# A selective scan's step on VectorE in four instructions, and GpSimd's product in one

## The edit

The product and the scan of a step become one instruction for each channel tile, in the order product 0, product 1, scan 0, scan 1. The semaphores `dA_ok`, `dbu_ok` and `scanned` count tiles in place of steps, and so do the waits on them. GpSimd's two products with C become one instruction over both tiles, with the row broadcast, and `c_mul` counts steps.

```diff
@@ gpsimd, unit
-                pool.wait_ge(scanned, STEPS * i + s + 1)
+                pool.wait_ge(scanned, GT * (STEPS * i + s + 1))
                 t = st[s % SLOTS]
-                for e in range(GT):
-                    nc.gpsimd.tensor_tensor(t[:, e, :], t[:, e, :], Cs[:, s % ROWS, :],
-                                            ALU.mult).then_inc(c_mul, 1)
+                row = Cs[:, s % ROWS, :].unsqueeze(1).broadcast_to([P, GT, T])
+                nc.gpsimd.tensor_tensor(t[:], t[:], row, ALU.mult).then_inc(c_mul, 1)
@@ tensor, state_sum
-            pe.wait_ge(c_mul, GT * (STEPS * i + s) + e + 1)
             if e == 0:
+                pe.wait_ge(c_mul, STEPS * i + s + 1)
@@ scalar, decay
-            if e == 0:
-                if n == 0:
-                    act.wait_ge(sp_ok, 2 * i + g + 1)
-                if not (early(i, 1) and s < SLOTS):
-                    act.wait_ge(scanned, STEPS * i + s - SLOTS + 1)
+            if e == 0 and n == 0:
+                act.wait_ge(sp_ok, 2 * i + g + 1)
+            if not (early(i, 1) and s < SLOTS):
+                act.wait_ge(scanned, GT * (STEPS * i + s - SLOTS) + e + 1)
...
@@ vector
+        def product(i, s, e):
+            g, n = s // NS, s % NS
+            if not (early(i, 1) and s == 0):
+                dve.wait_ge(scanned, GT * (STEPS * i + s - 1) + e + 1)
+            if e == 0 and n == 0:
+                dve.wait_ge(u_cp, 2 * i + g + 1)
+                dve.wait_ge(u_tail, 2 * i + g + 1)
+            at = slice(T * e, T * e + T)
+            nc.vector.tensor_tensor(dbu[:, at], u_ps[:, at], Bs[:, s % ROWS, :], ALU.mult).then_inc(dbu_ok, 1)
+
+        def scan(i, s, e):
+            dve.wait_ge(dA_ok, GT * (STEPS * i + s) + e + 1)
+            dve.wait_ge(dbu_ok, GT * (STEPS * i + s) + e + 1)
+            if e == 0 and not (early(i, 1) and s < SLOTS):
+                dve.wait_ge(y_mm, STEPS * i + s - SLOTS + 1)
+                dve.wait_ge(tail_sum, STEPS * i + s - SLOTS + 1)
+            nc.vector.tensor_tensor_scan(st[s % SLOTS][:, e, :], dA[s % SLOTS][:, e, :],
+                                         dbu[:, T * e:T * e + T], 0.0, ALU.mult, ALU.add).then_inc(scanned, 1)
@@ vector, unit
-                row = Bs[:, s % ROWS, :].unsqueeze(1).broadcast_to([P, GT, T])
-                nc.vector.tensor_tensor(by_tile(dbu), by_tile(u_ps), row, ALU.mult).then_inc(dbu_ok, 1)
+                for e in range(GT):
+                    product(i, s, e)
+                scan(i, s, 0)
                 if s == NS - 1:
                     copy_u_tail(i, 1)
                 elif s == STEPS - 1 and ahead:
                     copy_u_tail(i + 1, 0)
-                dve.wait_ge(dA_ok, STEPS * i + s + 1)
-                dve.wait_ge(dbu_ok, STEPS * i + s + 1)
...
-                nc.vector.tensor_tensor_scan(st[s % SLOTS].rearrange("p e t -> p (e t)"),
-                                             dA[s % SLOTS].rearrange("p e t -> p (e t)"), dbu, 0.0,
-                                             ALU.mult, ALU.add).then_inc(scanned, 1)
+                scan(i, s, 1)
```

More of the change, by code:

```diff
@@ L316, in fetch @@
             if used:
-                sp.wait_ge(dbu_ok, STEPS * i + 2 * (m - PAIRS_AHEAD) + 2)
+                sp.wait_ge(dbu_ok, GT * (STEPS * i + 2 * (m - PAIRS_AHEAD) + 2))
             sp.dma_start(Bs[:, at, :], rows[p, n:n + 2, :].unsqueeze(0).broadcast_to([P, 2, T])).then_inc(b_in[j], 16)
             if used:
-                sp.wait_ge(c_mul, GT * (STEPS * i + 2 * (m - PAIRS_AHEAD) + 2))
+                sp.wait_ge(c_mul, STEPS * i + 2 * (m - PAIRS_AHEAD) + 2)
             sp.dma_start(Cs[:, at, :],
@@ L375, in add_tail @@
                 pool.wait_ge(tail_ok, i + 1)
-            pool.wait_ge(c_mul, GT * (STEPS * i + s + 1))
+            pool.wait_ge(c_mul, STEPS * i + s + 1)
             if not (early(i, 1) and s == 0):
@@ L681, in current_nega @@
             if not early(k, 1):
-                act.wait_ge(dA_ok, STEPS * k)
+                act.wait_ge(dA_ok, GT * STEPS * k)
             nc.scalar.activation(nega[:], nega_all[:, k // B, :], ACT.Copy, scale=-1.0).then_inc(nega_cur, 1)
@@ L687, in decay @@
             g, n = s // NS, s % NS
-            if e == 0:
-                if n == 0:
-                    act.wait_ge(sp_ok, 2 * i + g + 1)
-                if not (early(i, 1) and s < SLOTS):
-                    act.wait_ge(scanned, STEPS * i + s - SLOTS + 1)
+            if e == 0 and n == 0:
+                act.wait_ge(sp_ok, 2 * i + g + 1)
+            if not (early(i, 1) and s < SLOTS):
+                act.wait_ge(scanned, GT * (STEPS * i + s - SLOTS) + e + 1)
             et = GT * g + e
[L694 to L697, removed]
+            nc.scalar.activation(dA[s % SLOTS][:, e, 1:T], dt[p][:, et, 1:T], ACT.Exp,
+                                 scale=nega[:, et * NS + n:et * NS + n + 1]).then_inc(dA_ok, 1)
         def copy_u(i, g):
@@ L701, in copy_u @@
             if not (early(i, 1) and g == 0):
-                act.wait_ge(dbu_ok, STEPS * i + NS * g)
+                act.wait_ge(dbu_ok, GT * (STEPS * i + NS * g))
             src = u[:, grp(g), :].rearrange("p e t -> p (e t)")
@@ L830, in copy_u_tail @@
             if not (early(i, 1) and g == 0):
-                dve.wait_ge(dbu_ok, STEPS * i + NS * g)
+                dve.wait_ge(dbu_ok, GT * (STEPS * i + NS * g))
             nc.vector.tensor_copy(u_ps[:, 0:UTAIL], u[:, GT * g, 0:UTAIL]).then_inc(u_tail, 1)
@@ L855, in unit @@
                     copy_u_tail(i + 1, 0)
-                dve.wait_ge(dA_ok, STEPS * i + s + 1)
-                dve.wait_ge(dbu_ok, STEPS * i + s + 1)
-                if not (early(i, 1) and s < SLOTS):
-                    dve.wait_ge(y_mm, STEPS * i + s - SLOTS + 1)
-                    dve.wait_ge(tail_sum, STEPS * i + s - SLOTS + 1)
-                nc.vector.tensor_tensor_scan(st[s % SLOTS].rearrange("p e t -> p (e t)"),
-                                             dA[s % SLOTS].rearrange("p e t -> p (e t)"), dbu, 0.0,
-                                             ALU.mult, ALU.add).then_inc(scanned, 1)
+                scan(i, s, 1)
                 if s == 1 and not early(i, 1):
@@ L1187, in scores @@
                 pe.wait_ge(kblk_ok, G)
-                pe.wait_ge(lay.dbu_ok, STEPS * UNITS)
+                pe.wait_ge(lay.dbu_ok, GT * STEPS * UNITS)
             if b or t:
@@ L1373, in square1 @@
             else:
-                act.wait_ge(lay.dA_ok, STEPS * LAST)
+                act.wait_ge(lay.dA_ok, GT * STEPS * LAST)
                 act.wait_ge(lay.u_ok, 2 * LAST)
```

## The program it belongs to

```python
dA  = exp(dt[..., None] * A)
dBu = dt[..., None] * Bm[:, :, None, :] * xi[..., None]
def step(h, t):
    da, dbu, c = t
    h = da * h + dbu
    return (h, einsum('bes,bs->be', h, c))
```

## Where the time went without the edit

| what | value |
|---|---|
| median of 3 runs | 2534.91 us (2529.45 to 2535.1) |
| the profiled execution's own time | 2532.93 us |
| its span in the profile | 2531.2 us |
| TensorE busy | 2194.0 us, 87% of the span |
| VectorE busy | 2201.2 us, 87% |
| GpSimd busy | 1973.7 us, 78% |
| ScalarE busy | 1622.7 us, 64% |
| mean granted TensorE clock | 0.942 of full speed |
| GpSimd, one product of 1152 columns (line 390) | 2637 ns, mean of 31 |

### Its profile

How to read it: one execution, slowest core, us unless ns; L and a number is a source line. 1 busy time by engine, 2 the same in 40 slices (tenths; PEclk the granted TensorE clock), 3 DMA queues, 4 the chain that set the end, 5 groups by cost and what they waited for, 6 DMA issues and landing times. The chain is left out here.

```text
span 2531.2 us, 21861 instructions
## 1 busy us (share of the span) xinstructions
PE 2194.0 (87%) x6128; PEld 1104.4 (44%) x6128; DVE 2201.2 (87%) x1273; ACT 1622.7 (64%) x2652; POOL 1973.7 (78%) x1714
## 2 busy tenths in 40 slices
PE   7698989898989898888989898989888888787888
PEld 5344444453535353444444353535344444333333
DVE  1899999999999999999999999999999999885552
ACT  5767685848576767677585858676766766433432
POOL 0689898989999898989898989889898989960000
PEclk9789999899999999999989998989999998888999
DMA  3343334434343444434433444433433444410000
GB/s 90 144 151 142 140 134 140 161 137 151 117 174 140 136 146 134 165 134 140 150 131 136 146 140 160 141 140 124 163 136 136 146 142 143 146 62 0 9 9 17
DMA packets 89019, 319.69 MB, mean 126 GB/s; under 512 B 14721, under 2 KB 19265, under 8 KB 88897
## 3 DMA queue, kind: packets, MB, share of 16 engines
q1 hardware_dynamic: 86256, 318.23, 35.8%
q10 hardware_dynamic: 2640, 0.06, 0.1%
HBM read 314.97 MB, written 3.28 MB: 126 GB/s over the span
## 5 line engine op out<-in xcount | busy, mean ns | idle before, releaser
L414 POOL TENSOR_TENSOR arena<-arena 128x576 f32<-128x576 f32 x1024 | 1419.1, 1408 | 232.2 <-DVE arena L861 232.0
L861 DVE TENSOR_TENSOR_SCAN arena<-arena,ps 128x1152 f32<-128x1152 f32 x512 | 1307.4, 2554 | 49.5 <-POOL arena L380 3.7
L507 PE MATMUL ps<-arena,ident 128*128 128x512 f32 x2048 | 1109.7, 647 | 170.7 <-POOL arena L414 87.7
L851 DVE TENSOR_TENSOR ps<-ps,arena 128x1152 f32<-128x1152 f32 x512 | 699.5, 1366 | 56.9 <-ACT ps L704 6.0
L507 PEld LDWEIGHTS ps<-arena,ident 128*128 128x128 f32 x2048 | 374.0, 199 | 588.2 <-POOL arena L414 329.3
L694 ACT ACTIVATE arena<-dt,nega 128x575 f32<-128x575 f32 x512 | 382.2, 765 | 17.6 <-DVE arena L861 16.9
L694 ACT ACTIVATE arena<-arena,nega 128x575 f32<-128x575 f32 x512 | 379.8, 764 | 17.5 <-DVE arena L861 16.9
L497 PE MATMUL ps<-xn,w_in 128*128 128x288 f32 x1024 | 307.2, 427 | 21.3 <-ACT sz L597 14.6
L497 PEld LDWEIGHTS ps<-xn,w_in 128*128 128x128 f32 x1024 | 199.3, 198 | 188.0 <-ACT wexp L597 50.9
L465 PE MATMUL ps<-wexp,conv_diag 128*128 128x288 f32 x992 | 259.8, 405 | 0.0
L380 POOL TENSOR_TENSOR arena<-arena 128x128 f32<-128x128 f32 x512 | 234.0, 457 | 0.1
(11 more groups left out here) (160 smaller groups left out, 1953.4 us busy)
## 6 DMA issues: line engine op xcount, KB each, us to landing
arena<-bc_rows SPq DMA_DIRECT2D x512, 576.0 KB, 3.9
w_in<-in_w_dram SPq DMA_DIRECT2D x4, 1024.0 KB, 5.1
w_out<-out_w_dram SPq DMA_DIRECT2D x4, 512.0 KB, 4.0
arena<-w_dram SPq DMA_DIRECT2D x2, 1024.0 KB, 6.3
outT_dram<-arena SPq DMA_DIRECT2D x8, 256.0 KB, 2.0
h<-xT_dram SPq DMA_DIRECT2D x2, 768.0 KB, 8.4
bc_rows<-rstd SPq DMA_DIRECT2D x16, 72.0 KB, 1.6
h<-xT_dram SPq DMA_DIRECT2D x2, 256.0 KB, 5.0
```

Source lines behind the costliest of these rows:

```text
L414: nc.gpsimd.tensor_tensor(t[:, e, :], t[:, e, :], Cs[:, s % ROWS, :], ALU.mult).then_inc(c_mul, 1)
L507: mm = nc.tensor.matmul(y_ps[:, lo:lo + MAIN], ident[:], st[s % SLOTS][:, e, 0:MAIN], start=n == 0, stop=n == NS - 1)
L851: nc.vector.tensor_tensor(by_tile(dbu), by_tile(u_ps), row, ALU.mult).then_inc(dbu_ok, 1)
L861: nc.vector.tensor_tensor_scan(st[s % SLOTS].rearrange("p e t -> p (e t)"), dA[s % SLOTS].rearrange("p e t -> p (e t)"), dbu, 0.0, ALU.mul ...
```

## Expected

The prediction took VectorE to set the pace where the change acts. From 2535 us it took 108 us for shorter steps and added 24 us of waiting: 2451, given as 2450 us, range 2425 to 2495.

## On the chip

Run time went down by 4.2%.

| | before | after |
|---|---|---|
| median | 2532.18 us (4 runs) | 2426.21 us (2424.18 to 2430.32, 4 runs) |
| ratio | | 0.9584, 95% interval 0.9563 to 0.9604 |
| span in the profile | 2531.2 us | 2428.6 us |
| mean granted TensorE clock | 0.942 | 0.944 |
| VectorE's first product to its last gate (starts) | 72.55 to 2257.0 us | 72.62 to 2154.3 us |

The change takes 106 us off the median. In the traces the spans differ by 102.6 us, and the stretch from the first product to the last gate by 2184.5 - 2081.7 = 102.8 us: all of it lies in the recurrence. TensorE's mean granted clock is nearly the same in both, so it does not explain the gain.

What follows compares the result with a forecast made beforehand.

Steps and rivals of the forecast that it cites:

- The handover can be hidden, and GpSimd's single product is a side matter: VectorE's step: waiting two places back hides about 0.1 us empty per handover; GpSimd's merged product gains less per step.
- A step of 3.90 us: VectorE's recurrence step after the split: 2 x (0.66 + 1.29) = 3.90 us, 0.21 less, 108 us over 512 steps.
- 24 us given back in waits: VectorE's waits, chiefly its gate's for TensorE: 1.5 us more in each of 16 units, 24 us.
- The gate waits behind a GpSimd that runs late at unit borders: VectorE's gate: its 29.1 us of waits for TensorE in 15 units were put down to GpSimd running late at unit borders.

## Looking back

### Why the time fell by 106 us, and where the prediction missed

The main cause is that VectorE no longer stands still at its own results. Before, a step was one product and one scan, each needing the instruction just ahead of it, and each such handover left about 0.1 us empty. In the order product 0, product 1, scan 0, scan 1 every instruction needs one that is two places back, and starts while the one ahead still runs. The step went from 4.11 to 3.82 us although it has two instructions more. The same four instructions in the order product 0, scan 0, product 1, scan 1, which only sets each scan behind its own product, took 2610.4 us: 184 us more than the kernel after and 78 us more than the kernel before. So splitting as such costs, and the order pays. VectorE's idle time ahead of its scans and products fell from 49.5 and 56.9 us to 11.9 and 22.9.

The Trainium skill, in "VectorE: DVE Perf Modes", section "The DRAIN you can't avoid", says of two neighbours that "the next op does not start until the 8-stage pipe empties", and that leaving semaphores out between them gains nothing. By that the two orders would take the same time, and they took 2426 and 2610 us. The trace differs too: scans of 1.34 us start 1.25 us apart where the second needs nothing of the first (a pair takes 2.59 us), and the measurement decides. The same section of the Trainium skill says that a next instruction which is not held starts earlier, and the independent neighbours here agree with that: they start about 0.09 us before the one ahead ends.

Point by point:

- *The handover can be hidden, and GpSimd's single product is a side matter.* Right. With GpSimd's product put back to two instructions the kernel took 2435.3 us, so the split alone brings 97 us; with the single product alone in the kernel before it took 2535.2 us, no gain.
- *A step of 3.90 us.* Mis-sized: 3.82 was measured. The pair of products came as forecast (1.31 us against 1.32), the pair of scans did not (2.51 against 2.58). A half scan lasts 1.337 us, not 1.36: from 2.554 us for 1152 columns and 1.337 for 576, the fixed part is 2 x 1.337 - 2.554 = 0.12 us, where the estimate took 0.17 from a copy and a gate, two other instructions. The overlap of scans was 0.09 us, not 0.07. Over 512 steps the gain before any waiting is about 150 us, not 108. The Trainium skill, in the section "The TRN2 errata — SBUF-src ops pay a fixed extra latency per instruction" of "VectorE: DVE Perf Modes", gives (N + 151)/0.96 ns for a float32 `tensor_tensor` add of N columns, which makes 757 ns an estimate for a product of 576; the trace agrees nearly, with 750.
- *24 us given back in waits.* Mis-sized: about 150 - 103 = 47 us are missing. Waits of VectorE for other engines explain 40 of them: the gate's wait for the finished sums grew by 17.7 us, that of a group's first product for ScalarE's copy of `u` into PSUM by 16.8, a term that the prediction did not have, and those of the scans by 5.6 (from 3.7 + 2.3 + 0.2 to 5.1 + 4.1 + 2.6). Some 5 more were never to be had: at the 32 gates of before the instruction behind the scan was already independent, and started 2.48 instead of 2.65 us after it. The gain before waiting came out some 42 us larger than forecast and what is missing some 23 us larger. The two errors have opposite signs, so it is in part luck that 2450 us was only 24 us too high.
- *The gate waits behind a GpSimd that runs late at unit borders.* This step failed. The gate waits because TensorE has a unit's last sums behind the matmuls of the next unit's norm, which wait for ScalarE. With the sums put first in the kernel after, the gate's waits fell from 46.8 to 9.1 us. The trace of the kernel before shows the same order: at one border GpSimd's last products were ready at 1163.15 us; the norm's matmuls, after 3.32 us of waiting, began at 1164.51, the last of the unit's sums at 1169.08 and the gate at 1170.14.
- *What gives back part of the gain.* With the sums put first the kernel still took 2430.0 us: the wait moved to ScalarE's copy of `u`, where it grew from 22.8 to 61.2 us. With half of the convolution's products left out as well, it took 2402.5 us and the copy cost 31.5; with half of them left out and the sums in their old place, 2428.1 us, no gain. So what is given back hangs on two holds in each unit: the sums behind the norm's matmuls, and ScalarE's copy behind its readouts of TensorE's results. With the sums first, 49.9 of the 61.2 us fall on copies behind a readout of the convolution. With both holds loosened, 17.7 of the 31.5 us still do, and 7.6 fall on copies behind a readout of the projection that gives `z`. That in these runs both had to be loosened is shown; whether another order of the same work would give the 24 us is not, as the faster run leaves work out.

### What to carry to other kernels

Where an engine runs a chain in which every instruction needs the one ahead of it, two independent chains laid alternately can be worth their extra fixed costs: compare the pitch of dependent neighbours with that of independent ones in the trace (here 0.1 us of empty time against 0.09 us of overlap). Size the halves from the instruction itself rather than from a similar one. And price what is given back by asking, for each wait that is to shrink or grow, what stands ahead in the queue of the engine waited for; a wait that is taken away alone may turn up at the next hold.

### What was not expected of the hardware

GpSimd's two products of 576 columns take about 2.78 us from start to end and one of 1152 columns 2.63. Over 512 steps that is 77 us of GpSimd's time, but it was worth only 9 us beside the faster VectorE: 2435.3 us with two, 2426.2 with one. In the kernel with one, GpSimd stood idle 195 us for VectorE's scans. And two waits of a unit traded almost one for one when a unit's last sums were put ahead of the norm's matmuls: 37.7 us less at the gate, 38.4 more at the copy of `u`, and a time within 4 us.
